# Moving the next expert's preparation inside the second half of an expert

### What is the reference?

```python
hidden = jax.nn.gelu(jnp.einsum('ecd,edf->ecf', expert_in, w1))   # e=8, c=1024, d=512, f=2048
expert_out = jnp.einsum('ecf,efd->ecd', hidden, w2)
y = expert_out[expert_idx, pos_c] * (gate * keep)[:, None]
```

### Which lines change?

In the second half of an expert, the four transposes move to after chunks 0, 3, 6 and 9, the sums and parts of the next expert's weight pair 1 move from chunk 6 to chunk 11, behind the last slot sums, and the scatters and gathers are placed anew. The high parts of weight pair 2 (`w1_hi(e, 2)`, ScalarE) move from behind the last results of pair 0 into the results of pair 1, behind the copies from PSUM, and their low parts (`w1_lo(e, 2)`, GpSimd) move to the first pair of the expert. VectorE's sums of pair 2, and the time at which its weights are loaded, stay where they were.

```diff
--- before.py
+++ after.py
@@ -1279,10 +1279,10 @@
     dve_waits_met, pool_waits_met, sp_waits_met = sem("dve_waits_met2"), sem("pool_waits_met2"), sem("sp_waits_met2")
 
     X_BANK, W_BANK, Z_BANK = 4, 5, 6
-    TRANSPOSES = (1, 4, 8, 10)
-    NEXT_W1 = 6
-    SCATTERS = (1, 2, 3, 5)
-    GATHERS = (9, 11, 12, 13)
+    TRANSPOSES = (0, 3, 6, 9)
+    NEXT_W1 = 11
+    SCATTERS = (1, 2, 4, 5)
+    GATHERS = (7, 8, 10, 12)
 
     def AHEAD(j):
         return (2, 3) if j == 0 else (j + 3,)
@@ -1368,7 +1368,7 @@
                     load_w2(e, j + 4)
                 elif more:
                     load_w2(e + 1, j + 4 - CHUNKS)
-                if j == FC + NEXT_W1 and more:
+                if j == FC + 6 and more:
                     load_w1(e + 1, 2)
 
         load_w1(0, 0)
@@ -1524,6 +1524,8 @@
             act.wait_ge(x_step, 4 * n + 2)
             after(act, c12_ready, n)
             act.activation(u2_copy[:, :], psum[:, X_BANK, :], ACT.Copy).then_inc(copied, 1)
+            if p == 1:
+                w1_hi(e, 2)
             act.wait_ge(c12_ready, n + 1)
             after(act, hT_lo, CHUNKS * e - FC + 2 * p + 2)
             act.activation(kept[:, 2 * p, :], psum[:, W_BANK, :], ACT.Gelu_apprx_tanh).then_inc(gelu_done, 1)
@@ -1574,7 +1576,6 @@
                     w1_hi(e + 1, 1)
             if more:
                 up_results(e + 1, 0)
-                w1_hi(e + 1, 2)
 
         w1_hi(0, 0)
         w1_hi(0, 1)
@@ -1586,7 +1587,6 @@
             block_sums(0, t - 1)
         block_sums(0, TILES - 1)
         up_results(0, 0)
-        w1_hi(0, 2)
         over_experts(act, expert)
 
     @block.vector
@@ -1866,7 +1866,7 @@
 
         def expert(e, more):
             for p in range(PAIRS):
-                if 0 < p < PAIRS - 2:
+                if p < PAIRS - 2:
                     w1_lo(e, p + 2)
                 elif p + 2 == PAIRS and more:
                     w1_lo(e + 1, 0)
@@ -1888,8 +1888,6 @@
                     scatter(e, 0, (SCATTERS.index(j),))
                 if j in GATHERS:
                     gather_rows(e, 1, (GATHERS.index(j),))
-            if more:
-                w1_lo(e + 1, 2)
             scatter(e, 1, range(TILES))
 
         for t in range(TILES):
@@ -1900,7 +1898,6 @@
             sums_lo(0, t)
         pool.wait_ge(wa_lo, 1)
         w1_lo(0, 1)
-        w1_lo(0, 2)
         over_experts(pool, expert)
         pool.wait_ge(scattered, 16 * SLOTS * E)
 
```

### Where does the old version spend its time?

One profiled execution on the slowest core, in us unless ns is written; L12 is line 12 of the kernel. 1 busy time (PEld: TensorE's weight loads), 2 busy tenths in 40 slices (PEclk: granted clock), 3 DMA queues, 4 the chain that ended last, 5 costly groups with the idle time before them and its releaser, 6 DMA issues. The chain is left out here.

```text
span 3005.6 us, 47872 instructions
## 1 busy us (share of the span) xinstructions
PE 2889.4 (96%) x14607; PEld 2432.4 (81%) x14607; DVE 1834.9 (61%) x3596; ACT 1560.8 (52%) x4121; POOL 1314.5 (44%) x1266
## 2 busy tenths in 40 slices
PE   8899999999999999999974999999999999999998
PEld 7688888888888888888863878878787878878786
DVE  6567677676676776766754464654647464554633
ACT  4455555555555555555533555555555555555553
POOL 1433333333334333333324646565564646555452
PEclk9999999999999999999986999999999999999999
DMA  7211021111211121111102333342433334233322
GB/s 253 76 57 56 22 78 52 50 56 36 64 59 42 56 69 39 52 56 42 43 29 92 113 109 104 106 129 80 128 106 105 122 98 129 94 116 97 120 71 74
DMA packets 166050, 246.59 MB, mean 82 GB/s; under 512 B 37289, under 2 KB 82577, under 8 KB 165959
## 3 DMA queue, kind: packets, MB, share of 16 engines
q1 hardware_dynamic: 148551, 197.09, 20.7%
q0 software_dynamic: 17408, 48.48, 5.2%
HBM read 186.69 MB, written 60.75 MB: 82 GB/s over the span
## 5 line engine op out<-in xcount | busy, mean ns | idle before, releaser
L32 PE MATMUL psum<-wh,hT 128*128 128x512 f32 x3072 | 724.8, 393 | 20.0 <-DVE wh L1697 19.9
L1175 POOL TENSOR_TENSOR probs<-exp_scores,inv_sums 128x512 f32<-128x512 f32 (+1 forms) x512 | 348.9, 703 | 820.0 <-PE psum L630 461.2
L32 PEld LDWEIGHTS psum<-wh,hT 128*128 128x128 f32 x3072 | 577.9, 189 | 145.3 <-DVE wh L1697 19.5
L32 PE MATMUL psum<-xb,wa 128*128 128x512 f32 x2688 | 622.7, 390 | 13.6 <-POOL xb L1824 11.6
L32 PEld LDWEIGHTS psum<-xb,wa 128*128 128x128 f32 x2688 | 505.6, 188 | 121.0 <-issue 14.4
L824 ACT ACTIVATE exp_scores<-psum,neg_max 128x154 f32<-128x154 f32 x1024 | 384.4, 392 | 77.5 <-DVE neg_max L931 75.2
L32 PE MATMUL psum<-wo,attnT 128*128 128x512 f32 x1536 | 414.1, 405 | 1.5 <-DVE attnT L913 1.4
L32 PE MATMUL psum<-xT,wq 128*128 128x512 f32 x1536 | 383.3, 398 | 5.7 <-PEq L97 4.2
L32 PEld LDWEIGHTS psum<-xT,wq 128*128 128x128 f32 x1536 | 288.4, 189 | 74.6 <-issue 4.5
L32 PEld LDWEIGHTS psum<-wo,attnT 128*128 128x128 f32 x1536 | 271.4, 189 | 47.2 <-DVE attnT L913 1.8
L32 PE MATMUL psum<-probsT,values 128*128 128x512 f32 x1152 | 280.4, 397 | 0.2
(11 more groups left out here) (185 smaller groups left out, 4174.9 us busy)
## 6 DMA issues: line engine op xcount, KB each, us to landing
w_raw<-in_L_ffn_w_dram SPq DMA_DIRECT2D x256, 256.0 KB, 2.8
w_raw<-in_L_ffn_w_dram SPq DMA_DIRECT2D x64, 512.0 KB, 4.5
x_in<-in_x_dram SPq DMA_DIRECT2D x16, 1024.0 KB, 5.2
partial<-in_x_dram SPq DMA_DIRECT2D x64, 256.0 KB, 2.7
x_dram<-x SPq DMA_DIRECT2D x16, 1024.0 KB, 5.2
out_dram<-x SPq DMA_DIRECT2D x16, 1024.0 KB, 7.3
values_dram<-stage SPq DMA_DIRECT2D x8, 640.0 KB, 4.7
keys_dram<-stage SPq DMA_DIRECT2D x4, 1232.0 KB, 8.0
```

What stands on the lines that cost most here:

```text
L32: ins = pe.matmul(out, stationary(s), moving(m), start=first and n == 0, stop=last and n == len(PASSES) - 1, skip_group_check=added)
L1175: ins = pool.tensor_tensor(probs[:, cols].rearrange("p (h n) -> p h n", n=wide)[:, :, 0:n], exp_scores[:, u % 2, :, first:first + n], inv_ ...
```

### How fast was the old version?

| what | value |
|---|---|
| median of 3 runs | 3010.64 us (3004.98 to 3011.39) |
| profiled execution, its own time | 3007.3 us |
| its span in the profile | 3005.6 us |
| TensorE (PE) busy | 2889.4 us, 96% |
| VectorE (DVE) busy | 1834.9 us, 61% |
| ScalarE (ACT) busy | 1560.8 us, 52% |
| GpSimd (POOL) busy | 1314.5 us, 44% |
| PE idle before `down` matmuls, ended by VectorE's low part of w2 (L1697) | 19.9 us in 7 waits |

### Did it help?

New time over old: 0.9952, so close to no change.

| | median us | lowest to highest | runs |
|---|---|---|---|
| kernel before | 3009.73 | 3004.98 to 3011.39 | 6 |
| kernel with the change | 2994.39 | 2991.67 to 2998.44 | 6 |

The ratio is 0.9952 with a 95% interval of 0.9940 to 0.9964, so the change makes the kernel 0.36% to 0.60% faster. The profiled execution of the changed kernel took 2998.44 us, the slowest of its six; its span is 2996.7 us.

A forecast was written before the change was run, and what follows sets the result against it. TensorE was taken to bound the kernel, held up by VectorE where the change acts. A gain of 33 us less 9 to 11 given back made 22 to 24 us less: 2988 us, range 2976 to 3004.

The forecast's parts named there:

- Where TensorE is held up, and by what: Second half of an expert: TensorE waits 2.83 us for VectorE's piled-up work; spreading it saves 31 to 35 us in all.
- What the next up gives back: Next expert's up: later weight work delays VectorE's addition and ScalarE's first copy, costing 1 to 1.5 us each, 7 to 10 together.
- The move of pair 2's high and low parts: Weight parts of pair 2 on ScalarE and GpSimd: the move lies in their idle time and costs nothing on TensorE.
- The strongest way to a slower kernel: Next up: VectorE's delayed addition makes TensorE stand 5.5 us or more and its clock fall, giving about 3018 us.

### Why was the prediction right in its direction and too large in its gain?

The prediction was 2988 us, 22 to 24 us less than before, in a range of 2976 to 3004; the kernel took 2994.4 us, 15.3 us less. The main cause of the measured outcome is that VectorE no longer falls behind in the second half of an expert: TensorE's wait for its low parts of w2, 19.9 us in 7 waits, is gone, and the second half (the down matmuls behind the last up of an expert, until the next expert's first up) went from 57.24 to 52.62 us, which is 32.4 us over 7 experts. About 12 us of it come back in the next expert's up of pair 0, and 8.2 us in the up of pair 2. Of the forecast's excess, 8.2 us are that move of pair 2, which it put at nothing, and 1 to 3 us the up of pair 0. Its sum took 9 to 11 us for what it had just estimated as 7 to 10; the larger figure was the nearer one, but no reason was given for it.

- **Where TensorE is held up, and by what.** The prediction read the 2.83 us wait and the slow matmuls around it as VectorE's work piled up by the weight work at chunk 6 and slot sums at 8 and 10, and expected 31 to 35 us from spreading it. That was right in place and size, 32.4 us. It put the gain down to the slot sums having more room, and there it was wrong about which part does it. With the weight work alone moved to chunk 11, the second half falls to 52.62 us. With the transposes spread (and the change's scatters and gathers) but the weight work left at chunk 6, it grows to 58.82 us; slot and weight sums then meet at chunk 6, and in that trace VectorE stands 2.77 us for the buffer that they share. The weight work is what stalls the second half. The gain is the wait and, in four of the seven second halves, also the lowered clock behind it: in one of them the 24 matmuls after the wait took 6.93 us instead of 5.44, with a granted clock of 0.57 in the first 3.3 us. Part of the weight work's price is not work: beside GpSimd's weight parts three subtractions of VectorE took 5.48 us in the kernel before instead of 2.04.
- **What the next up gives back.** The prediction foresaw that the moved weight work would end inside the up of pair 0 and make VectorE's additions and ScalarE's first copy late. It gave 1 to 1.5 us for an expert, 7 to 10 us together. The mechanism was right and its size too small: the up went from 9.58 to 11.29 us on average, 1.7 us for an expert and 12.0 us together. I had given VectorE's first addition a delay of about 2 us against its earliest time; measured from the start of the up it starts at 8.45 us instead of 5.74, 2.7 us later. What TensorE then waits for is ScalarE's first copy (0.33 us) and VectorE's second addition (0.85 us). With the sums of pair 2 moved behind the additions the wait for the addition is gone, the up takes 10.15 us and the kernel 2985.4 us against 3007.1 before on the same chip. So the order of those sums decides over 1.14 of the 1.7 us, though only because VectorE comes late: in the kernel before the order was the same and TensorE did not wait. VectorE comes late because the weight parts on GpSimd, now beside its low parts of w2, stretch these from 1.88 to 4.62 us. If the weight work is moved to chunk 11 while the transposes stay, the up takes 14.28 us and the kernel 3006.9 us against 3008.6: the whole gain of the second half is given back there. So what the spread transposes, with the scatters and gathers placed anew, are good for is that the late weight work comes earlier.
- **The move of pair 2's high and low parts. This step failed.** The prediction said that it "lies in idle time of ScalarE and GpSimd and costs nothing on TensorE". It costs 1.03 us in each of 8 experts, 8.2 us by PE's timeline. Made alone on the kernel before, it gave 3014.6 us against 3008.6; with it taken out of the change, the kernel took 2987.6 us against 3008.6. That is close to the 2988 us of the prediction, which had this step at nothing and the other two nearly right. GpSimd had idle time at that place, but its parts now run while VectorE makes low parts of hidden values and the sums of pair 3, and they slow it: two low parts took 2.46 us instead of 1.29 and the first sum 1.51 instead of 0.42. ScalarE waits for the sums and makes its first copy of pair 2's results later, and TensorE stands 0.7 us for it. With GpSimd's low parts of pair 2 left out and ScalarE's high parts kept, these were back at 1.29 and 0.42 us, the wait went and the kernel took 2986.4 us against 3007.1. I had looked for idle time on the engine that got the work, and not at what runs on VectorE in that time.
- **The strongest way to a slower kernel,** a wait of 5.5 us or more in each up of pair 0 with a falling clock, did not come. The waits there were 0.33 and 0.85 us and the granted clock stayed at 1.00.

The Trainium skill, page "SBUF — State Buffer", section "Who interferes with whom", says that a VectorE instruction with two SBUF inputs contends with a GpSimd instruction that reads SBUF, while one with at most one SBUF input doesn't (outside the two-port performance modes), and that the shared ports are an exclusive lock, so that one side waits for the whole of the other's instruction. This case's trace agrees. In the changed kernel two VectorE subtractions of a PSUM operand beside GpSimd's weight parts kept their usual 0.7 us:

```profile
1987.88 1.29 POOL L1805 TENSOR_TENSOR wa<-w_raw,wa 128x512 fp32r<-128x512 f32 x1 [3.10 <-ACT wa L1506]
1988.23 0.69 DVE L1708 TENSOR_TENSOR c<-psum,p_copy 128x512 f32<-128x512 f32 x1 [0.65 <-PE psum L32]
...
1989.13 0.73 POOL L1807 TENSOR_TENSOR wa<-w_raw,wa 128x256 fp32r<-128x256 f32 x1
...
1989.50 0.70 DVE L1710 TENSOR_TENSOR psum<-psum,p_copy 128x512 f32<-128x512 f32 x1 [0.58 <-PE psum L32]
```

Beside GpSimd's low part of slot sums, a subtraction of two SBUF operands took 2.49 us instead of 0.68 and ended 0.55 us after GpSimd's (at 1960.61 and 1960.06 us):

```profile
1957.65 2.41 POOL L1824 TENSOR_TENSOR xb<-block_sums,xb 128x1024 fp32r<-128x1024 f32 x1 [3.42 <-ACT xb L1493]
...
1958.12 2.49 DVE L1723 TENSOR_TENSOR hT<-kept,hT 128x512 fp32r<-128x512 f32 x1 [0.72 <-ACT hT L1551]
```

What stays open: the span up to the first up of the expert part differs by a few us between profiled executions (1624.16 us before, 1628.30 with the change), and the sum of the stages is 3 us short of the difference of the medians, which is within the interval of that difference (10.8 to 18.1 us). Neither was followed up. The 0.6 us by which the up of pair 0 is still longer with the sums of pair 2 moved behind the additions (10.15 instead of 9.52 us) are put down to the wait for ScalarE's copy (0.33 us in the trace) by reading and not isolated by a run. What the new places of scatters and gathers do by themselves was not measured.

### What carries over to other kernels?

When two pieces of preparation compete for one engine's lead, moving one of them can look worthless, or harmful, alone: here the later weight work gave -1.7 us (not clear of noise) and the spread transposes +8.6 us singly, and together they gave -21.0 us, because the later place of one is only cheap once the other has made room. Before work is moved into the idle time of one engine, look at what its neighbours do in that time: here GpSimd's subtractions stretched VectorE's operations where both of VectorE's operands were in SBUF, one of them from 0.68 to 2.49 us beside 2.41 us of GpSimd's. The Trainium skill, page "Perfetto Trace Analysis", section "Optimizing Scalar/DVE Operations", says that the two share an SBUF read port, so that offloading work from one to the other might not help; here merely moving GpSimd's work in time cost 8.2 us. And in an engine's order, put whatever TensorE waits for ahead of sums that are wanted only a pair later; that one swap was worth 8 us by PE's timeline, and about 6 us by the medians (21.7 us less than before on its chip, against 15.3 us with the change alone).

### What did the runs show of the hardware that was not expected?

The granted clock didn't react alike to like waits. In the kernel before, a wait of 2.8 to 2.9 us stood in each of the 7 second halves. In the 3.3 to 3.5 us behind it the granted clock was between 0.54 and 0.72 in four of them and stayed at 1.00 in the other three. The four took 57.4 to 57.7 us and the three 56.8 us; the gap is no larger because TensorE, at its full clock, then stood 0.5 to 0.6 us for GpSimd's low part of slot sums ahead of the next up. With only the weight work moved, a wait of 2.85 to 2.87 us stood in each of the 7 ups of pair 0, and the clock fell behind five of them and stayed at 1.00 behind two; the up took 14.0 to 15.5 us with the fall and 13.8 us without. In the changed kernel, where no wait in the experts behind the first is over 0.9 us, all seven second halves took 52.61 or 52.62 us.
